# Graph attention, four-head passes: a sixth aggregation bank, turned weights in the bank of the query rows, two reordered engine programs

## The edit

In the four-head passes the aggregation has six PSUM banks instead of five. The eighth bank is won by placing the turned weights (`ex_t`) in columns 384 to 511 of the bank that holds the query rows, whose columns 0 to 383 are written by `Q`. Two waits order the two uses: the first query-row matmul of window w waits until all weighings of window w-2 are done, and the score step of window w waits until the weights of window w-1 have been copied. The fourth weighing moves ahead of the scans on VectorE. On TensorE `Q0 Q1` move behind `G2`, `C3` ahead of `G4`, and `C4 C5` ahead of `G5`. In the eight-head passes only the column offset of `ex_t` changes.

```diff
-    ORDER_V_SUMS = order("W0 P12 P13 W1 P14 P15 W2 t D1 A0 A1 D2 A2 W3 A3 D3 A4 A5 B A6 A7 A8 A9 A10 A11 L")
+    ORDER_V_SUMS = order("W0 P12 P13 W1 P14 P15 W2 t W3 D1 A0 A1 D2 A2 D3 A3 A4 A5 B A6 A7 A8 A9 A10 A11 L")
...
-    ORDER_T_SUMS = order("l G0 C1 G1 Q0 Q1 G2 Q2 Q3 G3 G4 C3 G5 C4 C5 G6 G7")
+    ORDER_T_SUMS = order("l G0 C1 G1 G2 Q0 Q1 Q2 Q3 G3 C3 G4 C4 C5 G5 G6 G7")
...
-        NU, NB = WC // UC, 3 if dots else 5
+        NU, NB = WC // UC, 3 if dots else 6
...
-            px = s.ps("px", [P, 512])
-            sc_t, ex_t = pc[:, 0:P], px[:, 2 * P:3 * P]
+            px = s.ps("px", [P, 512]) if dots else pq[0]
+            sc_t, ex_t = pc[:, 0:P], px[:, 3 * P:4 * P]
...
                         if q == 0:
                             e.wait_ge(s_red, w + 2)
+                            if w >= 2:
+                                e.wait_ge(s_m, (w - 1) * NQ)
...
                         e.wait_ge(s_q, 2 * w + quads(w) // 2)
+                        if w:
+                            e.wait_ge(s_ex, w)
                         sc = scw[:, w % 2, :, :]
```

## What the kernel has to compute

```
z = (x @ W).reshape(n, 4, 64)
el = sum(z * al, -1); er = sum(z * ar, -1)
e = leaky_relu(el[src] + er[dst], 0.2)
ex = exp(e - segment_max(e, dst)[dst])
alpha = ex / segment_sum(ex, dst)[dst]
out = segment_sum(z[src] * alpha[:, :, None], dst)
x = elu(out + x + b)
```

## Where the time went without the edit

| what | value |
|---|---|
| median of 3 runs | 6194.75 us (6178.83 to 6194.96) |
| profiled execution | 6195.96 us, span 6194.2 us |
| granted TensorE clock, mean | 0.785 of full speed |
| busy: PE, DVE, ACT, POOL | 4526.7, 3916.9, 3567.1, 3729.6 us |
| gathers of the first four-head pass | 440, started from 1345.3 to 1895.6 us |
| gathers of the second four-head pass | 440, started from 1994.0 to 2544.5 us |

### Its profile

One profiled execution on the slowest core, in us unless ns is written; L12 is line 12 of the kernel. 1 busy time (PEld: TensorE's weight loads), 2 busy tenths in 40 slices (PEclk: granted clock), 3 DMA queues, 4 the chain that ended last, 5 costly groups with the idle time before them and its releaser, 6 DMA issues. The chain is left out here.

```text
span 6194.2 us, 82576 instructions
## 1 busy us (share of the span) xinstructions
PE 4526.7 (73%) x21528; PEld 3319.6 (54%) x21528; DVE 3916.9 (63%) x9715; ACT 3567.1 (58%) x9073; POOL 3729.6 (60%) x3968
## 2 busy tenths in 40 slices
PE   4970277757776677657887987888996888996675
PEld 3860144434444444455665975666884665773443
DVE  7640233347776677769998438999447999663333
ACT  3860143335554555467776766776666777556554
POOL 0777677757773777447775327775326776216775
PEclk9765566667777677788888997888997888997666
DMA  1320233334542445258886128886227886324333
GB/s 56 110 82 3 67 108 106 105 103 136 135 134 77 134 134 136 84 179 239 236 235 192 63 99 238 236 240 182 90 84 238 239 240 204 105 92 128 105 105 103
DMA packets 395662, 864.24 MB, mean 140 GB/s; under 512 B 93353, under 2 KB 203851, under 8 KB 391763
## 3 DMA queue, kind: packets, MB, share of 16 engines
q0 software_dynamic: 209680, 608.73, 34.6%
q1 hardware_dynamic: 177296, 246.02, 11.9%
q10 hardware_dynamic: 8243, 4.30, 0.2%
HBM read 743.33 MB, written 115.44 MB: 139 GB/s over the span
## 5 line engine op out<-in xcount | busy, mean ns | idle before, releaser
L769 POOL DMA_INDIRECT ring<-tab_kv,idx_i x1044 | 990.1, 948 | 366.7 <-issue 290.6
L769 POOL DMA_INDIRECT ring<-tab_z,src_i x880 | 835.3, 949 | 286.2 <-issue 267.5
L1218 PE MATMUL pp<-ring,oh 128*128 128x256 f32 x1760 | 774.0, 590 | 311.9 <-DMA ring<-tab_h,idx_i 122.2
L845 PE MATMUL pp<-ring,scratch 128*128 128x264 f32 x1760 | 737.0, 549 | 255.9 <-DVE ring L1035 129.3
L1352 DVE TENSOR_TENSOR acc<-acc,pp 128x256 f32 x880 | 370.5, 421 | 716.5 <-PE pp L1218 647.3
L845 PE MATMUL pp<-ring,X 128*128 128x264 f32 x2088 | 642.9, 442 | 244.3 <-DVE acc L1043 238.6
L1218 PEld LDWEIGHTS pp<-ring,oh 128*128 128x128 f32 x1760 | 459.7, 287 | 626.3 <-DMA ring<-tab_h,idx_i 222.1
L1043 DVE TENSOR_TENSOR acc<-acc,pp 128x264 f32 x1576 | 666.1, 423 | 175.2 <-DVE acc L1043 101.2
L788 PE MATMUL pq<-Qs,oht 128*128 x4176 | 647.7, 308 | 127.4 <-DVE X L955 82.9
L875 ACT ACTIVATE oht<-oht,part_c 128x1024 bf16<-128x1024 bf16 x284 | 323.9, 1140 | 570.3 <-DMA oht<-lo_row_s 361.8
L845 PEld LDWEIGHTS pp<-ring,scratch 128*128 128x128 f32 x1760 | 393.1, 256 | 469.6 <-issue 202.4
(11 more groups left out here) (362 smaller groups left out, 9062.9 us busy)
## 6 DMA issues: line engine op xcount, KB each, us to landing
oht<-lo_row_p SPq DMA_DIRECT2D x174, 256.0 KB, 4.6
oht<-lo_row_s SPq DMA_DIRECT2D x110, 256.0 KB
drow<-in_dst SPq DMA_DIRECT2D x25, 1024.0 KB
tab_h<-hs SPq DMA_DIRECT2D x25, 1024.0 KB, 4.4
tab_kv<-X SPq DMA_DIRECT2D x50, 396.0 KB, 2.7
tab_kv<-X SPq DMA_DIRECT2D x50, 384.0 KB, 3.4
ring<-tab_kv,idx_i POOLq DMA_INDIRECT x1044, 3.8
ring<-tab_z,src_i POOLq DMA_INDIRECT x880, 2.9
```

Source lines behind the costliest of these rows:

```text
L769: nc.gpsimd.indirect_dma_start(out=one(w, c, 0, row), out_offset=None, in_=table, in_offset=bass.IndirectOffsetOnAxis(ap=idx[:, w * WC + c ...
L845: last = nc.tensor.matmul(pp[(w * NU + n) % NB][:, 0:W8], oh[:, w % 2, UC * n + c, :], one(w, UC * n + c, 0, W8), start=(c == 0), stop=(c ...
L1218: last = nc.tensor.matmul(bank[:, c * D:(c + 1) * D], oh[:, b, 2 * k + c, :], ring[:, b, k, c, :], start=True, stop=True)
```

## Measured

Slower: a run takes 4.2% more time than it did.

The changed kernel takes 6451.12 us as the median of 8 runs (6443.84 to 6465.35), against 6194.82 us before: a ratio of 1.042, with a 95% interval of 1.0407 to 1.0434. That is 256 us slower; the forecast was 6228 us, within 6186 to 6258.

The account below looks back on a forecast made before the run. GpSimd's gathers were taken to bound the four-head passes at 20.06 us a window; a new loop adds 25 us a pass, the drain returns about 7, net 2 x 18 = 36 us: 6228 us predicted, range 6186 to 6258.

Parts of the forecast that it names:

- what bounds the passes: Four-head passes: GpSimd's gathers set the pace, 1.254 us each, 20.06 us a window; more banks and earlier rescaling shorten only the end.
- the loop and its first half: Four-head rounds: query rows wait for the fourth weighing, 2.2 us later; index-row load at 11.1 us, exponential at 16.7.
- two units and their additions take about 1.8 us: Aggregation units 10 and 11, now behind turned weights and factor: about 1.8 us with additions, estimated from 0.5 us a unit.
- the stretch from the exponential: Turned weights and factor on TensorE: from exponential at 14.49 to 15.98 us before, now from 16.7 to 18.2.
- The sum: Four-head round: score step near 20.0 us, round from 20.06 to about 21.2; taken as 1.0 us a round, 25 a pass.
- the drain alone: Strongest way to not slower: load lands over a microsecond sooner, loop under 20.06 us, 6188 us; chance within 0.3%: 0.29.
- the last two windows and the drain give back about 7 us a pass: End of each four-head pass: about 7 us saved, as gathers are ahead by then and the shorter orders count.

## Review

### Why the prediction had the loop but not its length

**Main cause.** The change takes 256 us because it closes a loop inside each round of the four-head passes, 24.9 us long where the gathers need 20.06: fourth weighing, query rows, index-row load (three buffers), one-hot matrices, exponential, turned weights, the last two units of the aggregation's third quarter (units 10 and 11), four additions, score step, next round. A fourth index-row buffer, which opens only the link between query rows and load, brought the changed kernel from 6451 to 6223 us, so 228 of the 256 us run through it. With these two units also put back ahead of the turned weights the kernel took 6204 us, the same as before (ratio 0.9995 to 1.0022).

**Right: what bounds the passes.** The forecast said that GpSimd's gathers, 1.254 us each and 20.06 us a window, set the pace, and that more banks and earlier weighing remove waits that cost nothing. The kernel with the loop opened at both places and all else as changed shows it: six banks, no gain. The Trainium skill, in Perfetto Trace Analysis, section Matmul Optimizations, advises to use all eight PSUM banks; the kernel did so before and after, and handing the eighth to the aggregation moved the time by a ratio of 1.0009 (0.9995 to 1.0022) where the gathers set the pace.

**Right: the loop and its first half.** The forecast put the query rows 7.06 us into the round, the columns step at 11.1 and the exponential at 16.7. Measured: 7.22, 11.47 and 17.04.

**Wrong: "two units and their additions take about 1.8 us".** This is the step that failed. From the start of units 10 and 11 to the score step it took 4.54 us: 2.27 to the first addition and 2.27 for four additions. Two things were missed. TensorE reports units by fours (one semaphore count stands for four units), so the whole third quarter counts as ready only when its last unit is done: units 8 and 9, finished long before, are added behind the exponential too. With each unit reported by itself the same stretch took 2.63 us and the kernel 6351 us, 100 us less, in one run. And the 0.5 us a unit was read from the last quarter, which ran at a clock of 1.00 (1865.76 to 1867.80 in the trace of before), where units 10 and 11 ran at 0.50, before the change as after it. The trace of before had the price itself: these two units started at 1862.83, the first addition came 2.27 us later, at 1865.10, and three more followed. It cost nothing there, as VectorE then still waited 1.12 us for gathered rows.

**Wrong: the stretch from the exponential, taken from a row at the higher clock.** From the start of the exponential to the next unit, with the turned weights and the factor between, the forecast had 1.49 us, as in the round read before, and it took 2.13. In that round the granted clock over them and the units behind was 0.98, close to the 2.4 GHz level, with units 10 and 11 right ahead of them and a wait of 0.40 us; after the change it was 0.50, the 1.2 GHz level, behind a wait of 4.92 us. The low level is no accident of one round: from the exponential's start to the copy of the turned weights it took at least 2.23 us in all 56 windows after the change, and less than 2.2 us, down to 1.47, in 31 of 56 before. The Trainium skill, in TensorE: Matmul & The Clock Gate, section What's actually happening, says that the array gets half of its clock pulses after it has idled. The two rows agree with it in their levels, but that the long wait lowered the clock is not shown: the clock had fallen to 0.50 before it began, after only 0.76 us without a matmul. With the turned weights ahead of units 10 and 11 as the only change, TensorE waited 1.48 us in the round read, and the same stretch took at least 2.22 us in all 56 windows. So the new order alone was enough for the low level, and the row from the old order was not a price for the new one.

**The sum.** The score step was forecast at 20.0 us into the round and came at 23.71: 0.3 us from the later exponential, 0.6 from the slower turned weights and factor, 2.7 from the units and additions, of which the report by fours makes 1.9 and the low clock of the two units the other 0.8. The round grew by 4.86 us, not by 1.0 to 1.2. Times 25 rounds and two passes that is 243 us, of 252 measured in the passes. No kernel changed the clock alone, so its share is read from rows. The forecast's own total also has a slip: 6194.75 and 36 make 6231 us, not 6228, and its 6188 us for the drain alone would be 6181 by its 7 us a pass.

**Wrong: "the last two windows and the drain give back about 7 us a pass".** Where the loop was opened at both places, the passes were shorter by 1 us each, in one trace of each kernel.

**Two halves.** The turned weights ahead of units 10 and 11, alone on the old kernel, cost 112 us. The rest of the change with that order undone cost 111 us over before. Together they cost 256. In the second of these the loop closes through another place, the last quarter of the aggregation behind the exponential, awaited by the first addition of the next round; taking the score step's wait away did not help (6353 us with five banks and without it, 6309 with six banks and with it), since the first weighing of the next round waits for the same copied weights, 2.44 us in the round read. The forecast had no term for this second place. How the 44 us between these two divide was not tried bank by bank; the traces show the stretch from the first addition to the query rows 1.38 us longer with five banks, with a wait for a bank in it.

### What to carry to other kernels

When a change makes one engine wait for another, follow the path from that wait once around until it comes back to itself: a round of a software pipeline can't be shorter than such a loop, however idle the engines are in it. Look for the edges that are not in the diff: how many buffers a load has, how many results one semaphore count stands for, which results stand behind the wait in an in-order program. Take prices from rows whose neighbours stay the same: an operation that moves behind a wait may run at another clock than in its old place. Where the new link can't be avoided, one more buffer at the cheapest edge of the loop may open it.

### What the runs showed of the hardware

TensorE's granted clock was 0.50 in the stretch behind a wait of 4.92 us in the round read, where the stretch from the exponential to the next unit took 2.13 us, against 1.49 us at a clock of 0.98. It had fallen before that wait, after 0.76 us without a matmul, and so had it ahead of units 10 and 11 in the round of before, which took 2.13 us where four units took 2.05 us at 1.00. The same instructions thus have two prices within one round. The mean clock of the whole kernel tells almost nothing of this (0.785 and 0.770). The gathers took 949 ns each in both kernels.
